# Residuals of the last tiles added on TensorE, statistics read from PSUM, and selectors scaled by the deviations

## What was changed

In the drain, the rows of the last four tiles (with the bias already in them) are written by an identity matmul into the PSUM banks in which the projection then accumulates (`residual`; the banks are 1, 5, 6, 7 in place of 1, 7, 5, 0). VectorE takes the statistics straight from PSUM, and ScalarE copies the sums out to SBUF. The token sums of the last group no longer use standardised rows: the selector is multiplied by each row's reciprocal deviation, and a second product, of a matrix of -1 with the selector scaled by deviation and mean, takes the mean off. The same holds for the two further tiles. GpSimd no longer adds pairs of standardised tiles; it standardises the last group but one, which VectorE did before. The probabilities of each of the last two sequences are copied half by ScalarE and half by VectorE, where before ScalarE copied one sequence and VectorE the other. One fill of `fill(1, 5)` at the last iteration and one behind it are gone.

```diff
@@ -212,11 +219,9 @@
 
         LT, CLS = 2, 3
 
-        PROJ = (1, 7, 5, 0)
+        PROJ = (1, 5, 6, 7)
...
+        last_tiles = ((h0[:, 2 * NG - 2, :], P), (h0[:, 2 * NG - 1, :], P), (h0[:, 2 * NG, :], P), (h0c[:, :], B))
...
             pool.memset(eps_col[:, :], EPS).then_inc(consts, 1)
             pool.memset(eps2_col[:, :], EPS * EPS).then_inc(consts, 1)
...
@@ -438,18 +447,18 @@
                     if g >= 1:
                         roots_c(g - 1)
 
+            pool.wait_ge(root_c, NG - 1)
+            pool.wait_ge(xpose_c, NG - 2)
+            for u in range(2):
+                last = pool.tensor_scalar(zh[:, u, :], h0[:, 2 * (NG - 2) + u, :], mvc[:, u, 0:1], rsc[:, u:u + 1],
+                                          ALU.subtract, ALU.mult)
+            last.then_inc(zh_done, 1)
             pool.wait_ge(zsum_done, NG - 2)
             pool.wait_ge(bn_done, 11)
             done = (NG - 2) * G
             for k in range(KC):
                 pool.tensor_scalar(zpre[:, k, 0:done], zsum[:, k, 0:done], zs_scale[:, k:k + 1], main_shift[:, k:k + 1],
                                    ALU.mult, ALU.add).then_inc(pre_done, 1)
-            pool.wait_ge(zh_done, NG - 1)
-            pool.wait_ge(xpose_a, NA)
-            pool.tensor_tensor(zz[:, 0, :], zh[:, 0, :], zh[:, 1, :], ALU.add).then_inc(zz_done, 1)
-            pool.wait_ge(zh7_done, 2)
-            pool.tensor_tensor(zz[:, 1, :], z7[:, 0, :], z7[:, 1, :], ALU.add).then_inc(zz_done, 1)
-
             pool.wait_ge(l_wall, 16)
             pool.wait_ge(r_dve, 6)
...
@@ -599,8 +608,8 @@
             for i in range(NPAIR + 1):
                 g = i // 2
                 if i > 0:
-                    probs_out(i - 1, 0)
-                if i % 2 == 1:
+                    probs_out(i - 1, 0, range(2 if i < NPAIR else 1))
+                if i % 2 == 1 or i == NPAIR:
                     probs_out(i - 1, 1, range(1))
                 if i < NPAIR:
...
@@ -625,17 +634,23 @@
                     y_out(i - 1)
             y_first_of_last()
             act.activation(table_probe[:, :], ones_row[0:1, 0:1], ACT.Sqrt)
-            for half in range(2):
-                slots = slice(2 * half, 2 * half + 2)
-                act.wait_ge(aggr_c, NG + 1 + 2 * half)
-                act.activation(sdc[:, slots], mvc[:, slots, 1], ACT.Sqrt, bias=eps2_col[:, :], scale=1.0 + EPS)\
-                    .then_inc(sqrt_c, 1)
-                if half == 0:
-                    act.wait_ge(negated, 1)
-                    act.wait_ge(xpose_a, NA)
-                    for u in range(2):
-                        act.activation(z7[:, u, :], h0[:, 2 * NG - 2 + u, :], ACT.Identity, bias=neg_mean[:, u:u + 1],
-                                       scale=rsc[:, u:u + 1]).then_inc(zh7_done, 1)
+            for u, (rows, n) in enumerate(last_tiles):
+                act.wait_ge(stats_l, u + 1)
+                if u == CLS:
+                    act.wait_ge(aggr_l, CLS + 1)
+                    act.activation(sdl[:, 2:4], mvl[:, 2:4, 1], ACT.Sqrt, bias=eps2_col[:, :], scale=1.0 + EPS)\
+                        .then_inc(sqrt_l, 1)
+                act.copy(rows, ps[0:n, PROJ[u], 0:C]).then_inc(h1_last, 1)
+                if u == 1:
+                    act.wait_ge(aggr_l, 2)
+                    act.activation(sdl[:, 0:2], mvl[:, 0:2, 1], ACT.Sqrt, bias=eps2_col[:, :], scale=1.0 + EPS)\
+                        .then_inc(sqrt_l, 1)
+            act.wait_ge(negated, 1)
+            act.wait_ge(xpose_a, NA)
+            act.wait_ge(h1_last, 2)
+            for u in range(2):
+                act.activation(z7[:, u, :], h0[:, 2 * NG - 2 + u, :], ACT.Identity, bias=neg_mean[:, u:u + 1],
+                               scale=rsl[:, u:u + 1]).then_inc(zh7_done, 1)
             act.activation(table_probe[:, :], ones_row[0:1, 0:1], ACT.Exp)
             act.wait_ge(xpose_r, 1)
...
-                    if b < B - 1:
+                    if i < NPAIR - 1:
                         pe.wait_ge(prob_cp, 4 * i + 2 * s + 2)
                     else:
-                        pe.wait_ge(prob_last, KC)
+                        pe.wait_ge(prob_cp, 4 * i + s + 1)
+                        pe.wait_ge(prob_last, s + 1)
                     for f in range(KC):
                         bank, at = (7, (2 * s + f) * T) if i < NPAIR - 1 else (2 + s, f * T)
...
+
+            def residual(u):
+                rows, n = last_tiles[u]
+                if u < LT:
+                    pe.wait_ge(bproj_done, NG + 1)
+                elif u == LT:
+                    pe.wait_ge(h1_done, NG - 1)
+                else:
+                    pe.wait_ge(y_cp, NPAIR - 1)
+                nc.tensor.matmul(ps[0:n, PROJ[u], 0:C], ident[0:n, 0:n], rows, start=True, stop=False,
+                                 skip_group_check=True)
 
             products(0)
...
@@ -889,6 +916,9 @@
                 g = i // 2
                 if i < NPAIR:
                     scores(i)
+                if i == NPAIR:
+                    for u in range(CLS):
+                        residual(u)
...
@@ -917,8 +947,10 @@
                     pe.wait_ge(lat_cp, NG)
                 if i % 2 == 1:
                     transpose_left(g)
-                if i >= NPAIR - 3:
-                    fill(2 if i < NPAIR else 1, 5)
+                if NPAIR - 3 <= i < NPAIR:
+                    fill(2, 5)
+                if i == NPAIR:
+                    residual(CLS)
                 if i % 2 == 0 and 2 <= g < NG:
                     transpose_z(g - 2)
                 if i % 2 == 1 and g + 2 < NG:
...
@@ -926,35 +958,44 @@
                 if i > 0:
                     weighted_values(i - 1)
 
-            fill(1, 5)
             pe.wait_ge(y_cp, NPAIR)
             pe.wait_ge(y_last, 1)
             last_rows = [ytile[:, :, NG - 1, u, :] for u in range(2)]
             last_rows += [yrest[:, :, 1:T0, :].rearrange("p k r b -> p k (r b)"), yrest[:, :, 0, :]]
             for bank, rows in zip(PROJ, last_rows):
                 for k in range(KC):
-                    last = nc.tensor.matmul(ps[0:rows.shape[-1], bank, 0:C], rows[:, k, :], wp[:, k, :], start=(k == 0),
-                                            stop=(k == KC - 1))
+                    last = nc.tensor.matmul(ps[0:rows.shape[-1], bank, 0:C], rows[:, k, :], wp[:, k, :], start=False,
+                                            stop=(k == KC - 1), skip_group_check=True)
                 last.then_inc(proj_mm, 1)
             fill(2, 4)
             pe.wait_ge(sels_done, 2)
-            for n in range(2):
-                pe.wait_ge(zz_done, n + 1)
-                for k in range(KC):
-                    c = (k * 2 + n) * G
-                    last = nc.tensor.matmul(ps[:, 3, c:c + G], zz[:, n, k * P:(k + 1) * P], seq_of_row[:, :], start=True,
-                                            stop=True, skip_group_check=True)
-                if n == 0:
-                    fill(1, 4)
+            pe.wait_ge(minus_set, 2)
+            pe.wait_ge(scaled_main, 2)
+            pe.wait_ge(h1_last, 2)
+            for k in range(KC):
+                c = (k * 2 + 1) * G
+                for u in range(2):
+                    nc.tensor.matmul(ps[:, 3, c:c + G], h0[:, 2 * NG - 2 + u, k * P:(k + 1) * P], sel_main[:, u, 0, :],
+                                     start=(u == 0), stop=False, skip_group_check=True)
+                for u in range(2):
+                    nc.tensor.matmul(ps[:, 3, c:c + G], minus[:, :], sel_main[:, u, 1, :], start=False, stop=(u == 1),
+                                     skip_group_check=True)
+            fill(1, 4)
+            pe.wait_ge(zh_done, NG - 1)
+            for k in range(KC):
+                c = k * 2 * G
+                for u in range(2):
+                    last = nc.tensor.matmul(ps[:, 3, c:c + G], zh[:, u, k * P:(k + 1) * P], seq_of_row[:, :],
+                                            start=(u == 0), stop=(u == 1), skip_group_check=True)
             last.then_inc(raw_main, 1)
-            pe.wait_ge(zh_last, 1)
+            pe.wait_ge(scaled_rest, 2)
+            pe.wait_ge(h1_last, CLS + 1)
             for k in range(KC):
-                nc.tensor.matmul(ps[:, 2 - k, 0:B], zh[:, LT, k * P:(k + 1) * P], seq_of_rest[:, :], start=True,
-                                 stop=False, skip_group_check=True)
-            pe.wait_ge(zh_last, 2)
-            for k in range(KC):
-                last = nc.tensor.matmul(ps[:, 2 - k, 0:B], zh[0:B, CLS, k * P:(k + 1) * P], ident[0:B, 0:B],
-                                        start=False, stop=True, skip_group_check=True)
+                for u, (rows, n) in enumerate(last_tiles[LT:]):
+                    nc.tensor.matmul(ps[:, 2 - k, 0:B], rows[:, k * P:(k + 1) * P], sel_rest[0:n, u, 0, :],
+                                     start=(u == 0), stop=False, skip_group_check=True)
+                    last = nc.tensor.matmul(ps[:, 2 - k, 0:B], minus[0:n, :], sel_rest[0:n, u, 1, :], start=False,
```

(89 more changed lines are left out.)

## The program it belongs to

```python
h = patchify(x) @ tok_W.T + tok_b                   # x (32, 3, 96, 96) -> (32, 36, 256)
h = concatenate([class_token, h], 1) + pos_embedding
h = concatenate([h, txt], 1)                        # (32, 69, 256)

z = layernorm(h)
q, k, v = (z @ w_lat @ w_heads for each of q, k, v) # latent 64, 16 heads of 16
att = softmax(causal(q @ k.T * 0.25))
h = h + (att @ v) @ w_proj + b_proj

x2 = layernorm(h)
z = layernorm(x2) * ln_g + ln_b
z_bn = batchnorm(mean(z, over the 69 tokens))       # one row for each sequence
probs = softmax(z_bn @ Wr + br)                     # 8 experts
idx, gate = argmax(probs), max(probs)
hid = relu(z @ W_down[idx] + b_down[idx])           # 256 -> 64
out = h + (hid @ W_up[idx] + b_up[idx]) * gate
```

## Where the time went without the edit

| | |
|---|---|
| median of 3 runs | 226.6 us (226.41 to 229.52) |
| the profiled execution | 228.27 us, its span 226.6 us |
| TensorE (PE) busy | 202.6 us, 89% |
| VectorE (DVE) busy | 160.9 us, 71% |
| ScalarE (ACT) busy | 122.6 us, 54% |
| GpSimd (POOL) busy | 97.6 us, 43% |
| granted TensorE clock, mean | 0.976 of full speed |

### Its profile

The page is one execution under the profiler, slowest core; times in us unless marked ns, Lnnn a source line. Parts: engine busy times, 40 slices in busy tenths (PEclk is TensorE's granted clock), DMA queues, the critical chain, the costliest instruction groups (busy, mean ns, idle before and its releaser), DMA issues.

```text
span 226.6 us, 6876 instructions
## 1 busy us (share of the span) xinstructions
PE 202.6 (89%) x2632; PEld 146.8 (65%) x2632; DVE 160.9 (71%) x356; ACT 122.6 (54%) x262; POOL 97.6 (43%) x241
## 2 busy tenths in 40 slices
PE   2787998998999999999999999798889789999993
PEld 2564676886687677777768766577666567555451
DVE  6594567288968978979897897869795833576562
ACT  0316445656847856765784785874676223443330
POOL 6474443606744573581674467317424301211110
PEclk9999999999999999999999999999999955999999
DMA  6993020008110010001001001001001120042424
GB/s 217 360 327 95 4 85 12 1 11 311 61 43 3 0 37 15 3 21 29 3 2 50 3 3 36 13 3 33 20 13 38 33 41 1 16 88 60 94 50 100
DMA packets 10567, 13.23 MB, mean 58 GB/s; under 512 B 2088, under 2 KB 8744, under 8 KB 10408
## 3 DMA queue, kind: packets, MB, share of 16 engines
q1 hardware_dynamic: 9272, 11.36, 17.5%
q10 hardware_dynamic: 1264, 1.44, 1.9%
HBM read 8.28 MB, written 2.26 MB: 47 GB/s over the span
## 4 chain that ended last, share of the span: by engine, by line
PE 64%; DVE 13%; ACT 12%; issue 5%; DMA 3%; POOL 1%; SPq 1%; ACTq 0%; POOLq 0%; DVEq 0%
PE ps L998 8%; PE ps L682 7%; PE ps L759 7%; PE ps L985 5%; PE ps L803 5%; PE ps L837 4%; PE ps L852 4%; PE ps L752 4%; PE ps L709 4%; ACT prob L535 3%; PE ps L740 3%; ACT qpair L515 3%; DVE mx L1105 3%; DMA zh<-in_tok_b 3%; DVE dif L1113 2%
## 5 line engine op out<-in xcount | busy, mean ns | idle before, releaser
L408 POOL TENSOR_TENSOR dif<-dif,rc 128x512 f32<-128x512 f32 x31 | 32.4, 1066 | 49.1 <-DVE rc L1139 49.1
L535 ACT COPY prob<-ps 64x512 f32<-64x512 f32 x62 | 36.3, 586 | 29.7 <-PE ps L803 27.9
L682 PE MATMUL ps<-wt,xin 128*128 128x256 f32 x108 | 27.3, 405 | 6.4 <-DMA wt<-in_wtok 4.2
L1105 DVE TENSOR_REDUCE mx<-ps 128x16 f32<-128x1024 f32 x16 | 19.6, 1224 | 18.8 <-PE ps L759 18.8
L682 PEld LDWEIGHTS ps<-wt,xin 128*128 128x128 f32 x108 | 20.9, 201 | 10.3 <-DMA wt<-in_wtok 4.2
L1137 DVE TENSOR_REDUCE total<-dif 128x16 f32<-128x1024 f32 x16 | 19.5, 1217 | 4.3 <-ACT dif L567 4.3
L1301 DVE SCALAR_TENSOR_TENSOR res<-ps,gate,res 69x256 f32<-69x256 f32 x32 | 15.3, 479 | 10.0 <-PE ps L998 9.7
L660 ACT ACTIVATE hid<-ps,wsel 64x69 f32<-64x69 f32 x32 | 10.0, 314 | 21.5 <-PE ps L985 21.5
L803 PE MATMUL ps<-ident,dif 128*128 128x128 f32 x128 | 20.2, 280 | 1.2 <-issue 1.2
L837 PE MATMUL ps<-prob,vz 69*32 69x69 f32 x1024 | 19.1, 225 | 1.4 <-ACT prob L545 1.1
L567 ACT ACTIVATE dif<-dif 128x1024 f32<-128x1024 f32 x16 | 16.9, 1057 | 6.2 <-DVE dif L1113 5.6
(11 more groups left out here) (194 smaller groups left out, 397.8 us busy)
## 6 DMA issues: line engine op xcount, KB each, us to landing
xin<-in_patches SPq DMA_DIRECT2D x8, 384.0 KB, 5.7
res<-h SPq DMA_DIRECT2D x64, 32.0 KB
out_rows<-res SPq DMA_DIRECT2D x7, 256.0 KB
wall<-in_experts SPq DMA_DIRECT2D x1, 1540.0 KB, 8.4
h<-in_txt SPq DMA_DIRECT2D x7, 128.0 KB, 4.5
wt<-in_wtok ACTq DMA_DIRECT2D x3, 256.0 KB, 3.5
xin<-in_patches SPq DMA_DIRECT2D x3, 128.0 KB, 3.8
posb<-in_pos_rows SPq DMA_DIRECT2D x1, 256.0 KB, 5.0
```

The lines of the kernel that those rows point to most:

```text
L408: pool.tensor_tensor(at, at, by.unsqueeze(3).to_broadcast([P, HQ, 2, QM]), ALU.mult).then_inc(norm_done, 1)
L535: act.copy(prob[0:QM, b % PS, f * HH:(f + 1) * HH, 0:QM], ps[f * QM:(f + 1) * QM, xp_bank(i, s), :].rearrange("p (h q) -> p h q", q=QM))\
L682: last = nc.tensor.matmul(ps[:, bank, 0:C], xin[:, n % XS, k, :], wt[:, k, :], start=(k == 0), stop=(k == KX - 1))
L1105: nc.vector.tensor_reduce(mx[:, :].rearrange("p (r c) -> p r c", r=HQ), ps[:, 0:HQ, 0:4 * QM].rearrange("p r (c k) -> p r c k", k=QM), AX_ ...
```

## Forecast, written ahead of the run

The prediction took the drain to be bound by latency, each engine waiting for the one before. The router 1.8 us later and a later clock fall made near 2 us of loss: 228.5 us, between 225.3 and 231.8 us.

## Measured

Run time went up by 1.8%.

| | before | changed |
|---|---|---|
| median of 4 runs each | 228.04 us (226.41 to 229.52) | 232.31 us (230.04 to 232.74) |
| ratio | | 1.0183, 95% interval 1.0125 to 1.0241 |
| the profiled execution | 228.27 us, span 226.6 us | 232.14 us, span 230.5 us |
| TensorE busy | 202.6 us | 208.3 us |
| VectorE busy | 160.9 us | 160.0 us |

The change makes the kernel slower by 1.8%. The two traces run together up to the end of the attention product at 169.8 us. The first expert product starts at 195.39 us in place of 191.00 us, and from there to the end of the span it is 35.1 us, against 35.6 us before. So the loss, 4.4 us at that product, lies within the drain.

The account below looks back on a forecast made before the run.

Parts of the forecast that it names:

- The number of products: Between scaled selectors and router: eight for the main tiles, four for the group before, eight for the rest, in place of six.
- their price: Narrow products before the router: two matmuls' weights at 0.63 us, so twenty about 6.4 us, with a fill 6.9 us.
- 1.8 us of delay at the router: End of the drain: the router would begin near 187.8 us against 186.01 us, because the path gains narrow matmuls.
- near 2 us in all: Whole kernel: the net loss expected with a later fall of the clock, giving 228.5 us.
- a later fall of the clock: Drain: TensorE's clock falls to half later than before; taken as likeliest, near 2 us of loss in all.
- 179.6 us: Behind the projection: estimated time at which the last statistics are ready, with VectorE's additions gone.
- the old 5.0 us: Router to first expert product: time paid at half clock before; a full clock would give some 1.6 us back.
- forecast 187.8 us: Router: its forecast start, after twenty narrow products and a fill, against 186.01 us before.
- the forecast 0.7 us: Between the last statistics, near 179.6 us, and the scaled selectors, near 180.3 us; both times were estimates.
- the strongest case against the forecast: Drain: clock falls at the start of the narrow products, kernel takes 232 us; slower by over 2% had chance 0.21.
- The later start: Last projection: begins about 0.9 us later, near 175.1 us; residuals cost about 1.4 us, shared copies are worth 0.7 us.
- the gain and the loss as one sum: Drain: router 1.8 us later, some 1.6 us back if the clock stays full, sum zero; otherwise up to 5 us more.

## Looking back

### Why the prediction was wrong

**The main cause.** The scaled selectors put twenty narrow products, one behind the other, between the last projection and the router. With the standardised rows and plain selectors back, and all else of the change kept, the kernel took 225.15 us in place of 232.31 us. Ten unread products added to that kernel brought it to 229.37 us: 4.2 of these 7.2 us come with the number of products. The other 3 us were not taken apart. In the changed kernel's trace TensorE also stands still for 0.71 us until the scaled selectors are there, and its projection runs at half clock, 5.51 us against 3.81 us with the plain selectors.

**The number of products was right, their price was not, and their sum came near by luck.** The prediction counted twenty, priced two at the 0.63 us of one row of weight loads, and gave all of them and a fill 6.9 us; in the trace they took 7.2 us (182.13 to 189.32). But at full clock two such products took 0.45 us, which makes some 5.0 us with the fill (an estimate from 20 times 0.22 us and 0.54 us). The rest, some 2.2 us, is the half clock at which the later ones ran, and that the prediction had meant to count apart. By the rows such a product costs its weights and not its own columns: two of 4 columns took 0.45 us in the changed kernel, two of 32 columns 0.47 us in the one with plain selectors, both at full clock. In the latter four weight loads of 128 rows took 0.53 us and four of 32 rows 0.52 us, all of 128 columns. The Trainium skill, "TensorE: Matmul & The Clock Gate", section "Step-by-step: what each phase is for", says that the time of a weight load goes by its columns and not by its rows; this trace agrees.

**The clock is the step that failed.** From its 1.8 us of delay at the router the prediction went to "near 2 us in all", with a later fall of the clock as the likeliest case: it gave that fall next to nothing, and gave nothing at all to a fall at the projection. In the trace the loss was 4.4 us at the first expert product. The projection ran at half clock and took 5.51 us, against 3.81 us in the kernel before, so that the last statistics came at 181.0 us and not at 179.6 us. With two unread matmuls put back into TensorE's stop ahead of it, it ran at full clock and took 3.69 us, and the router began 1.70 us earlier; the median of four runs fell by only 0.9 us, to 231.37 us, so whether they hold the clock up every time is not shown. The eight products of the further tiles took 3.9 us; at 0.22 us each they would have taken 1.8 us. From router to first expert product the old 5.0 us were paid at half clock again, as a later fall implies. The router began at 190.4 us, forecast 187.8 us. Of these 2.6 us, 1.4 us had arisen by the last statistics and 0.4 us between them and the first product (1.1 us against the forecast 0.7 us); the rest lies in the products and in the fill behind them.

The 232 us named as the strongest case against the forecast came, but not by its way: it had the clock fall at the start of the narrow products, and it fell at the projection and again when more than half of the twenty were done. The median of the kernel before also rose from 226.6 to 228.04 us with a fourth run, so 1.4 us of the miss are the base: against it the forecast was +1.9 us and the outcome +4.3 us.

**The later start was right.** It was put at 0.9 us, from residuals ahead of the transposes less the shared copies; the projection started 0.7 us later (174.87 us against 174.16 us). Moving the residuals ahead of the attention product of the last pair but one won 1.24 us up to the projection and brought the whole to 1.0011 of the kernel before.

**What the prediction did not see.** It took the gain and the loss as one sum. They can be parted: the residuals by TensorE, the statistics from PSUM, the shared copies and GpSimd's standardising of the last group but one are together worth 1.7% (0.983 of the kernel before, interval 0.974 to 0.992) once the selectors are left alone. And the work that the scaled selectors were to take off the path, standardising on ScalarE and a sum on GpSimd, no longer ends last once the other parts are in. In the kernel before it did end last for the main tiles. Its chain of waits:

```profile
179.17 1.10 ACT xh L637 x2
...
180.34 0.73 POOL xh L451
```

VectorE's additions and statistics of four tiles stood one behind the other there until 181.1 us. In the kernel with plain selectors VectorE has no additions, the statistics are there earlier, and the same two steps (177.74 to 179.70 us) run under the projection, TensorE's fills and the products of the group before. The stretch from the projection's end to the router is 4.4 us there, against 8.0 us in the kernel before.

### What to carry to other kernels

Folding a scaling into a matmul moves work to the engine that ends the chain if each folded term is a product of its own: a product of 4 columns cost 0.22 us here, the time of its weight loads, and one of 32 columns 0.46 us once the clock had fallen. Count the products between the last input and the next decision, price them at both clocks, and look whether the work to be folded away ends last at all once the other parts of the change are in. A change of several parts is worth parting on the chip: here the kernel gained 1.7% without the scaled selectors and lost 1.8% with them.

### What the runs showed of the hardware

The clock fell while TensorE was busy. In the changed kernel TensorE was busy 1.00 from 183 to 186 us, with narrow products and one fill, and the granted clock went from 1.00 to 0.58 in the last of these microseconds and then to 0.50. The Trainium skill, "TensorE: Matmul & The Clock Gate", section "HAM oscillation — how this bites in real kernels", tells of falls behind idle gaps; this one came without any stop just ahead of it, though TensorE had stood still for 0.71 us some 3 us earlier. The kernel with plain selectors shows it without even that: TensorE was busy 1.00 in every microsecond from 175 us on, and the granted clock was 0.60 from 182 to 183 us and 0.50 behind it. In the profiled runs of all seven kernels the clock fell between 181 and 186 us, and half rate held until 191 to 195 us; the changed kernel's narrow products in that stretch took 0.43 to 0.56 us in place of 0.22 us. What sets the moment of the fall the runs do not show.

A stop of the same length did not always bring a fall. TensorE waited 0.93 us ahead of the projection in the profiled runs of four kernels. In two of them (the changed one and the one without the -1 products) the projection then took 5.51 us on the chain, at half clock for most of it; in the two with plain selectors it took 3.81 us at full clock. What decides between them the traces do not show.
